# A fused attention and table-coded FFN on eight cores: VectorE's order within a turn, later row loads, an earlier table load and a longer ramp

## The diff under test

On VectorE, both one-hots of a turn move behind its maxima, row parts and mask operations (they stood one ahead and one behind), and the first k rows of the second half go behind the ramp's maxima; the mask's high part goes behind the table's first steps. On ScalarE's queue the table's load goes first, and the biases' load goes ahead of the first k weights. The second batch's rows are loaded in turn 3 instead of the ramp, its context in turn 5 instead of 3. The words of groups 4 and 5 are made in the ramp. The spread of groups 6 and 7 goes from turn 6 to turn 7 and waits there until the second rows of maxima have landed (`max_in` is 32). GpSimd's mask on the second half of v goes from turn 5 to 10, the next batch's norm one turn later, and one step moves to a later turn. On TensorE, pieces of the held projections change their places.

```
@@ -43,7 +43,7 @@
 REPS = 2
 WIDE = 2 * GROUP
 IDXS = 3
-FIRST_GROUPS = 4
+FIRST_GROUPS = 6
 NEG = 1.0e6
 LN2 = math.log(2.0)
 EPS = 1e-5
@@ -74,7 +74,7 @@
 
 
 
-FIRST_STEPS = ((8,), (9,), (10,), (11, 12), (13, 14), (15,), (16,), (17,), (18, 19), (20,), (21,), (22,), (23,))
+FIRST_STEPS = ((8,), (9,), (10,), (11, 12), (13, 14), (15,), (16,), (17,), (18,), (19, 20), (21,), (22,), (23,))
 EARLY = 6
 NEXT_JOBS = {9: ("k", 0), 11: ("q", 0), 17: ("v", 0), 19: ("v", 1), 25: ("k", 1), 27: ("q", 1)}
 STACK_TURNS = (4, 5)
@@ -142,7 +142,7 @@
 
 def words_turn(k):
     j = k // 2
-    return spread_turn(j) - (4, 2 if j % 2 else 3)[k % 2] if j > 2 else k % 2
+    return spread_turn(j) - (4, 2 if j % 2 else 3)[k % 2]
 
 
 def wait(eng, sem, value):
@@ -504,7 +504,6 @@
                 spread_words(sp, j)
             sp.wait_ge(max0_in, 32)
             sp.wait_ge(hold_done, len(HELD))
-            load_rows(1)
             stack(0, 2, 0)
 
             def load_group(n):
@@ -516,9 +515,13 @@
             def body(b, par, last=False):
                 for turn in range(TURNS):
                     for j in range(REPS, -(-GROUPS // 2)):
-                        if spread_turn(j) == b * TURNS + turn:
+                        if spread_turn(j) + (j == REPS + 1) == b * TURNS + turn:
+                            if j == REPS + 1:
+                                sp.wait_ge(max_in, 32)
                             spread_words(sp, j)
                     if turn == 3 and not last:
+                        load_rows(1)
+                    if turn == 5 and not last:
                         load_context(1, 1)
                     if turn == STACK_TURNS[b]:
                         stack(b, 3, b * TURNS)
@@ -614,7 +617,8 @@
             pool.wait_ge(mrow_out, 16 * (2 * MASKS + B))
             for s in (2, 3):
                 spread_mask(pool, 0, s)
-            load_indices(FIRST_GROUPS + IDXS - 1)
+            for k in range(FIRST_GROUPS, FIRST_GROUPS + IDXS):
+                load_indices(k)
 
             def send_inverse(b, half):
 
@@ -665,9 +669,9 @@
                 for turn in range(TURNS):
                     if turn == 0:
                         load_tm(b, par)
-                    if b == 0 and turn == 5:
+                    if b == 0 and turn == 10:
                         mask_values(0, 0, 1)
-                    if turn == 8 and not last:
+                    if turn == 9 and not last:
                         inv_std(b + 1)
                     if turn % QTURNS == 0 and (b > 0 if turn == 0 else not last):
                         s = turn // QTURNS - 1
@@ -740,11 +744,11 @@
                                place_of(e)[:, first:2, :], ACT.Copy).then_inc(ring_act, 1)
 
             act.wait_ge(ones_set, 1)
+            act.dma_start(lut_b[:, 0, :], lut.to_broadcast([P, LUT])).then_inc(small_in, 16)
             for b in range(B):
                 act.dma_start(num[b:P:32, 0, :], mask[b, :, :].to_broadcast([4, T])).then_inc(mask_in, 16)
+            act.dma_start(b_sb[:], bqk).then_inc(bias_in, 16)
             load_weight(act, "k", 0)
-            act.dma_start(b_sb[:], bqk).then_inc(bias_in, 16)
-            act.dma_start(lut_b[:, 0, :], lut.to_broadcast([P, LUT])).then_inc(small_in, 16)
             act.wait_ge(half_rdy, 1)
             act.activation(lt[:, 7:8], mhalf[:, 0:1], ACT.Exp)
             act.wait_ge(rows_in, 16)
@@ -788,11 +792,12 @@
             take_stack(("ks", 0, 0))
             for k in range(3):
                 make_words(act, k)
-            raise_part(("k", 0, 1))
             make_diagonals()
-            make_words(act, 3)
+            for k in range(3, FIRST_GROUPS):
+                make_words(act, k)
             take_stack(("ks", 0, 1))
             max_rows(act, 0)
+            raise_part(("k", 0, 1))
             take_stack(("qs", 0, 1))
             raise_part(("q", 0, 1))
             act.wait_ge(blank_out, 16)
@@ -1007,9 +1012,9 @@
             table_weights()
             norm_stats(0)
             normalise(0)
-            mask_high()
             table_scale()
             table_picked()
+            mask_high()
             dve.wait_ge(bias_in, 16)
             take_rows(0, 0, 0, "q")
             mask_low()
@@ -1023,10 +1028,10 @@
             cut_low(dve, ("k", 0, 0), 1)
             table_parts()
             table_diagonals()
-            take_rows(0, 0, 1, "k")
             for n in range(QTURNS):
                 maxima(0, n)
             take_max(0, 0)
+            take_rows(0, 0, 1, "k")
             for half in range(2):
                 take_v(0, 0, half)
             for t in range(2):
@@ -1070,9 +1075,6 @@
 
             def body(b, par, last=False):
                 for m in range(TURNS):
-                    for k in range(1, GROUPS):
-                        if hot_turn(k, 1) == b * TURNS + m:
-                            hot(k, 1)
                     for name, of, n in entries_of(b, m):
                         if name == "step":
                             maxima(of, n)
@@ -1085,17 +1087,18 @@
                     if not last and m - 2 in NEXT_JOBS and NEXT_JOBS[m - 2][0] in "kq":
                         name, half = NEXT_JOBS[m - 2]
                         cut_high((name, b + 1, half), 4 * b + 4 + 2 * half + "kq".index(name))
-                    for k in range(1, GROUPS):
-                        if hot_turn(k, 0) == b * TURNS + m:
-                            hot(k, 0)
+                    for t in (1, 0):
+                        for k in range(1, GROUPS):
+                            if hot_turn(k, t) == b * TURNS + m:
+                                hot(k, t)
                     if m == 0 and not last:
                         cut_high(("q", 0, 1), 3)
                         cut_low(dve, ("q", 0, 1), 3)
                     if m == 30 and not last:
                         table_unscale()
-                    if m == 7 and not last:
+                    if m == 8 and not last:
                         norm_stats(b + 1)
-                    if m == 9 and not last:
+                    if m == 10 and not last:
                         normalise(b + 1)
                     if m == 9 and b > 0:
                         masked_inverse(b - 1, 1 - par, 1)
@@ -1265,10 +1268,10 @@
             keep_warm(WARM)
             for e in FIRST:
                 fill(e)
-                if e == ("k", 0, 0):
-                    project(*HELD[0]).then_inc(hold_done, 1)
+                if e == ("mask", 0, 0):
+                    project(*HELD[0], pieces=(1,))
                 if e == ("ks", 0, 0):
-                    project(*HELD[3], pieces=(1,))
+                    project(*HELD[0], pieces=(3,)).then_inc(hold_done, 1)
                 if e[0] == "step" and e[2] in (1, 2, 3, 4):
                     ins = project(*HELD[1], pieces=(e[2] - 1,))
                     if e[2] == 4:
@@ -1277,6 +1280,8 @@
                     project(*HELD[2], pieces=(e[2] - 5,))
                 if e == ("max", 0, 0):
                     project(*HELD[2], pieces=(3,)).then_inc(hold_done, 1)
+                    project(*HELD[3], pieces=(1,))
+                if e == ("qs", 0, 1):
                     project(*HELD[3], pieces=(3,)).then_inc(hold_done, 1)
             pe.wait_ge(hold_out, 3)
 
```

## What the kernel has to compute

```
def reference(x, ctx, mask, Wq, bq, Wk, bk, Wv, bv, lut, gate_idx, up_idx, down_idx):
    # x, ctx (16, 256, 512) f32; mask (16, 1, 512); Wq, Wk, Wv (256, 256)
    x = x + xattn(layernorm(x), ctx, mask, mask, Wq, bq, Wk, bk, Wv, bv)
    x = x + ffn(layernorm(x), lut, gate_idx, up_idx, down_idx)
    return x

def xattn(target, source, target_mask, source_mask, ...):      # 16 heads of 16
    q, k, v = Wq @ target + bq, Wk @ source + bk, Wv @ source + bv
    dot = einsum("bhdt,bhds->bhts", q, k) / 4
    m = target_mask[:, :, :, None] * source_mask[:, :, None, :]
    amap = softmax(m * dot - (1 - m) * 1e6, axis=-1) * m
    return einsum("bhts,bhds->bhdt", amap, v).reshape(b, 256, t)

def ffn(x, lut, gate_idx, up_idx, down_idx):                   # 512 -> 1376 -> 512
    gate, up = x @ lut[gate_idx].T, x @ lut[up_idx].T          # lut has 16 entries
    return (silu(gate) * up) @ lut[down_idx].T
```

## Baseline

| | |
|---|---|
| time, median of 3 runs | 292.19 us (291.44 to 292.68) |
| the profiled execution's own time | 291.05 us |
| its span on the slowest core (core 3) | 289.2 us |
| spans of the eight cores | 286.7 to 289.2 us |
| busy: PE / VectorE (DVE) / ScalarE (ACT) / GpSimd (POOL) | 270.5 / 195.7 / 149.9 / 76.3 us |
| chain that ended last | PE 70%, DVE 13%, issue 6%, DMA 6%, ACT 2% |
| PE's wait for a DMA into `qs`, all / longest | 6.2 / 5.1 us |
| maxima, line 911: count, mean | 64, 1218 ns |
| one-hots, line 922: count, mean | 66, 782 ns |

### Profiler output for the unedited kernel

One profiled execution on the slowest core, in us unless ns is written; L12 is line 12 of the kernel. 1 busy time (PEld: TensorE's weight loads), 2 busy tenths in 40 slices (PEclk: granted clock), 3 DMA queues, 4 the chain that ended last, 5 costly groups with the idle time before them and its releaser, 6 DMA issues.

```text
span 289.2 us, 6157 instructions; the slowest of 8 cores (286.7 to 289.2 us)
## 1 busy us (share of the span) xinstructions
PE 270.5 (94%) x2448; PEld 142.0 (49%) x2448; DVE 195.7 (68%) x333; ACT 149.9 (52%) x223; POOL 76.3 (26%) x112
## 2 busy tenths in 40 slices
PE   8979988759999999999999999999899999999995
PEld 2445533123335533333333333446788656888764
DVE  6579899919897796898999988720644551444311
ACT  1284497436686687689898897786111020111100
POOL 7309352310252233383134501240240000000000
PEclk9999999959999999999999999999999999999999
DMA  5848499944299466399796664211113010000001
GB/s 132 222 104 287 154 309 246 324 158 158 53 294 299 123 224 230 118 283 314 197 333 177 246 242 150 80 54 51 46 36 111 0 39 36 0 3 2 0 36 37
DMA packets 23132, 42.75 MB, mean 148 GB/s; under 512 B 4716, under 2 KB 6964, under 8 KB 23104
## 3 DMA queue, kind: packets, MB, share of 16 engines
q1 hardware_dynamic: 16384, 27.73, 29.8%
q0 software_dynamic: 5024, 13.69, 16.5%
q10 hardware_dynamic: 1696, 0.94, 1.2%
HBM read 16.84 MB, written 2.51 MB: 67 GB/s over the span
## 4 chain that ended last, share of the span: by engine, by line
PE 70%; DVE 13%; issue 6%; DMA 6%; ACT 2%; ACTq 1%; DVEq 0%
PE ps_j L1181 16%; PE ps_u L1345 9%; PE ps_d L1362 9%; PE ps_g L1345 9%; PE ps_s L1189 7%; PE ps_o L1254 7%; DVE mx L911 6%; PE ps_t L1189 5%; DMA qs<-mt 4%; DVE onehot L922 3%; DMA lut_b<-lut 2%; ACT probs L765 1%; PE ps_s L1159 1%; PE ps_s L1164 1%; PE ps_g L1362 1%
## 5 line engine op out<-in xcount | busy, mean ns | idle before, releaser
L911 DVE TENSOR_REDUCE mx<-ps_s 128x2 f32<-128x1024 f32 x64 | 76.8, 1218 | 11.6 <-PE ps_s L1189 11.4
L765 ACT ACTIVATE probs<-ps_t 128x1024 f32<-128x1024 f32 x64 | 65.5, 1023 | 29.6 <-PE ps_t L1189 28.6
L1181 PE MATMUL ps_j<-onehot,diag 128*32 128x512 fp8e4 (+1 forms) x1008 | 66.4, 384 | 1.4 <-DVE onehot L922 1.1
L922 DVE TENSOR_SCALAR onehot<-spread,bits 128x1024 uint32<-128x1024 uint32 (+1 forms) x66 | 49.2, 782 | 1.8 <-PE ps_s L1181 0.9
L772 ACT ACTIVATE w<-ps_j 128x512 f16<-128x512 f32 (+1 forms) x63 | 37.4, 594 | 5.4 <-PE ps_j L1181 3.0
L1181 PEld LDWEIGHTS ps_j<-onehot,diag 128*32 128x32 f16 x1008 | 21.3, 96 | 36.5 <-issue 13.9
L577 POOL DMA_DIRECT2D idx_sb<-idx x33 | 21.0, 637 | 61.5 <-ACT words L435 59.5
L816 ACT ACTIVATE sil<-ps_g,scales 128x256 f32<-128x256 f32 (+1 forms) x22 | 10.4, 474 | 49.2 <-PE ps_g L1345 46.2
L1189 PE MATMUL ps_t<-qs,ks 64*128 64x512 f32 x128 | 28.4, 440 | 7.3 <-DMA qs<-mt 6.2
L1189 PE MATMUL ps_s<-ks,qs 64*128 64x512 f32 x128 | 31.5, 495 | 2.5 <-DVE mx L911 2.2
L1254 PE MATMUL ps_o<-probs,vt 128*17 128x512 f32 x256 | 33.2, 594 | 0.1
(11 more groups left out here) (147 smaller groups left out, 232.4 us busy)
## 6 DMA issues: line engine op xcount, KB each, us to landing
spread<-words SPq DMA_DIRECT2D x64, 256.0 KB, 4.0
idx_sb<-idx POOLq DMA_DIRECT2D x32, 256.0 KB, 4.8
ks<-kp SPq DMA_DIRECT2D x12, 128.0 KB, 3.9
qs<-qp SPq DMA_DIRECT2D x12, 128.0 KB, 3.0
xn<-x SPq DMA_DIRECT2D x2, 512.0 KB, 3.6
cm<-ctx SPq DMA_DIRECT2D x2, 512.0 KB, 8.1
num<-o_sb SPq DMA_DIRECT2D x32, 32.0 KB
rows<-x POOLq DMA_DIRECT2D x4, 256.0 KB, 3.5
```

Source lines behind the costliest of these rows:

```text
L765: act.activation(probs[:, g % 2, 2 * pp:2 * pp + 2, :], ps_t[:], ACT.Exp, scale=0.25).then_inc(exp_done, 1)
L911: dve.tensor_reduce(mx[:, s % 2, col:16:8], place_of(("step", b, n)), X, ALU.max).then_inc(ring_out, 1)
L922: ins = dve.tensor_scalar(onehot[:, k % 2, t, :, 0:n], half, (3, 1)[t], bits16[:].bitcast(U32), (ALU.logical_shift_left, ALU.logical_shift ...
L1181: ins = pe.matmul(look_place(n)[Q * g:Q * g + Q, 0:wide], diag[:, part, e, :], ones[:, e // 2:2 * wide:2], start=e == 0, stop=e == LQ - 1)
```

## Forecast, written ahead of the run

The prediction took TensorE as the limit over the span, except two places ahead of turn 9. Minus 3.3, minus 1.5 and minus 1.5, against plus 0.5 to 1, gave about minus 5.5 on 292.2: 286.7 us, between 283.0 and 290.8.

## On the chip

New time over old: 1.0215, so slower.

The changed kernel takes 298.09 us (median of 4, 297.78 to 298.62) against 291.81 us for the kernel before in the same measurement: ratio 1.0215, 95% interval 1.0182 to 1.0249. It is 6.3 us slower.

A forecast was written before the change was run, and what follows sets the result against it.

The forecast's parts named there:

- The one-hots: Behind the maxima, a one-hot lets TensorE run only one step ahead of VectorE: plus 0.5 to 1 us, k rows included.
- k's rows in the ramp: 0.7 us of k rows behind the ramp's maxima, where VectorE is the chain; within the plus 0.5 to 1 us.
- The forecast's way to the other side: Maxima still land near 60 us, clock still falls, TensorE waits 0.1 us for one-hots in most remaining turns: 294 us.
- The spread of 1 MB: Turn 8: taking groups 6 and 7's spread from ahead of the maxima cuts their wait from 6.8 to about 3.5: minus 3.3 us.
- the moved loads: Loads moved to turns 3 and 5 come in the same busy stretch and could eat part of the gain; no size given.
- The clock: From 61 to 65 us: with a short enough pause the clock stays at 1.00; minus 2 us, of which 1.5 counted.
- The ramp: Start of the kernel: table lands some 5 us earlier, but biases and k weights are waited for next; minus 1.5 us.

## Looking back

### Why the prediction was wrong

A gain to 286.7 us, within 283.0 to 290.8, was forecast; the kernel took 298.09 us, against 291.81 before, so the sign was wrong.

The main cause: in the changed kernel VectorE makes the second one-hot of each weight group behind the turn's second piece of work (rows of v, q or k, the parts of the maxima, or a second step), whose matmuls TensorE does last in that turn. The first one-hot stood behind them already. The look-up that needs the second comes on TensorE in the next turn, behind no more than two pairs of scores. TensorE's waits for one-hots rise from 1.1 us to 16.0 us, in 18 pieces. With the one-hots alone put back in the changed kernel it took 288.15 us, so their place costs 9.9 us; with them alone moved in the kernel before it took 301.44 us, 9.6 us more. With the one-hot behind the turn's maximum but ahead of the second piece the changed kernel took 287.74 us, no more than with the one-hots put back.

Step by step:

- **The one-hots: the step that failed.** The forecast gave them 0.5 to 1 us together with k's rows in the ramp, by the argument that behind the maxima they let TensorE run only one step ahead; they cost 9.9. It looked at the maxima alone, which by themselves cost no time, and overlooked the other pieces between them and the one-hot. Of 18 waits on core 3, 11 are in turns that follow a second piece of q, k, v or maxima: 0.77 us behind the parts of maxima alone, 0.88 us behind v, and 0.99 to 1.45 us where rows of q or k are taken or a mask operation comes on top. These 11 add up to 11.2 us, and a twelfth, 1.61 us, stands behind a turn's second step. The other six stand behind nothing but a maximum: 1.81 us in turn 1 and 0.58 us in turn 5, where VectorE had worked without a pause ahead of it, and four of 0.18 to 0.20 us later on. The forecast's way to the other side named late one-hots too, but at 0.1 us in most turns. The trace of before had the reason: VectorE stood idle 2.08 and 1.84 us beside the two matrices of v, and what is put behind such a wait inherits it. What k's rows cost in the ramp was not measured by itself.
- **Why 16 us of waits cost only 9.9.** On core 3 the waits for one-hots are 15.3 us more than with the one-hots put back (16.0 against 0.7). In return the waits for the maxima's DMA fall from 3.2 to 0.8 us, those for the maxima from 2.2 to 0.5, and one of 0.7 us for k weights in the ramp is gone: that leaves 10.5 of the 11.2 us by which the span of this core is longer (296.0 against 284.8). The time of a run goes by the slowest core, which was another one with the one-hots put back (286.2 us), so it shows 9.9. Waits ahead of a late transfer are partly free: up to turn 8 the waits for one-hots are 4.0 us, while the DMA of the maxima, which TensorE waits for 2.5 us there otherwise, costs it 0.8. From the first matrix of v to the first gate matmul of the FFN, where TensorE waits little for anything else (1.4 us for maxima and their DMA with the one-hots put back), it is 108.3 us before, 115.9 changed and 108.3 with the one-hots put back: plus 7.6, by waits for one-hots of 8.5 us.
- **The spread of 1 MB: the right mechanism, mis-sized.** It was said to hold the maxima up by 3.3 us of a wait of 6.8. But 6.84 us is the length of the transfer in the chain, on the core where it was longest; TensorE waited for it 5.1 us there, and 2.4 to 5.1 us over the eight cores. With the one-hots as before and all else changed the transfer took 4.0 us on average over the seven cores whose chain has it, with the spread early again 6.3 over all eight, and 5.3 in the kernel before. So the spread is worth 2.3 us, and the rest of the change takes 1.0 of it back, as the forecast said that the moved loads could; that it is the loads is not shown. In time, the spread early again made 292.59 us of 288.15: 4.4 us, about 2 of them in the clock.
- **The clock: missed.** 1.5 us was counted because the pause would be short enough. With the one-hots put back the clock over the whole run was 1.000 on four cores, where the longest wait for the maxima's DMA was 1.4 to 1.8 us, and 0.987 to 0.994 on the other four, where it was 2.4 to 3.0 us. On core 3, with 2.48 us, it was 0.50 from 58 to 60 us. The spans of the first four were 281.3 to 282.9 us, of the others 284.8 to 286.2. The time is that of the slowest core, so the gain of four cores doesn't count.
- **The ramp: nearly the size forecast, little in the sum.** The first look-up starts at 33.8 us instead of 35.1, a mean over the cores, so 1.2 us earlier where 1.5 was forecast. With the spread early again TensorE waited 2.0 us and more for the k weights, now issued later, on three cores, whose first look-ups started at 35.1 to 36.0 us, and the run was no faster than before (292.59 us). A third place was left out of the forecast: in the kernel before, VectorE's work, maxima and one-hots above all, is the chain from 32.1 to 50.4 us, so TensorE is not the limit there either.

Together, what was forecast as a gain of about 6.3 us is one of 3.7 us, and the loss beside it was 9.9 us instead of 0.5 to 1.

The Trainium skill, page "PSUM — Partial Sum Buffer", section "Engine vs sequencer instructions", says that VectorE's queue is strict FIFO. The trace agrees: with the one-hot behind v VectorE stood idle for 1.96 us ahead of v's rows and made the one-hot after them, and with the one-hot ahead of v it was made before that wait, and 1.30 us of idle time were left.

### What to carry to other kernels

When an operation moves within an engine's order, list every wait that it now stands behind, not only the busy time: an operation behind a result that the other engine makes last in its turn is late however idle its own engine is (VectorE was 66% busy here, and TensorE waited 0.77 to 1.45 us for it each time). Work that needs nothing new belongs in the idle time ahead of such a result. And a bulk transfer that may come later should be held back behind a small one that TensorE waits for: here that was worth 4.4 us of 292, some 2 of them in the clock. And look at more than one core before a wait is priced: the forecast took a transfer of 6.84 us from the core where it was longest, and the mean over the eight was 5.3.

### What the runs showed of the hardware

- The clock fell after a short pause on some cores and not on others. In the changed kernel TensorE waited 1.81 us up to 40.21 us on core 3, and the granted clock was 0.78 from 40 to 42 us, 0.50 from 42 to 44. A wait of 1.61 us at 47.82 and one of 0.83 us at 59.30 left it at 1.00. All eight cores had that first wait, of 1.80 or 1.81 us, and on cores 0, 1, 5, 6 and 7 the clock stayed at 1.00 from 40 to 46 us.
- At the half clock eight matmuls of probabilities and values took 1.71 us of the chain (at 41.28 us), at the full clock 0.86 to 1.10.
- How long an 8 KB transfer took went with what was issued ahead of it: with all but the order of the one-hots changed, 5.85 to 6.94 us of the chain over the cores with the 1 MB spread ahead of it, and 3.33 to 4.72 us with the spread held back.
